# One dense quad in place of two, choices two steps later, and the tail's tiles from two lists

### Which function is being tuned?

```python
x = x + gnn(layernorm(x), adj, ...)
xf = layernorm(x).reshape(-1, 128)
idx = argmax(xf @ router_w.T + router_b, axis=-1)          # one expert of 32
h = relu(einsum('nd,ndh->nh', xf, W1[idx]) + b1[idx])       # 32 hidden
out = relu(einsum('nh,nhd->nd', h, W2[idx]) + b2[idx])
return x + out
```

### Which lines change?

One quad (the last) stays unsorted in place of two. The first choice comes at step 11 and not at step 9, and the loop makes 19 choices in place of 22, so 20 groups are left for the tail. They are not chosen one by one: `list_tiles` works out all tiles from a running sum over the experts, one list for three groups of full tiles (at the end of step 30), and one for the other 17 groups after the last sorted quad. The first three groups are loaded and prepared inside step 31 and worked on around the last quad's end. The tail has six row buffers in place of four. 12 of the 32 fill stores are issued by ScalarE's queue. The preparation of the dense quad's biases (`dense_setup`) moves from step 3 to the tail, after the third group's output. The rest of the dense pieces go one per group.

```diff
-FIRST_PICK = 9
-PICKS = QUADS - 1 - FIRST_PICK
-DENSE = 2
+FIRST_PICK = 11
+DENSE = 1
 SORTED = QUADS - DENSE
-LATE = -(-(SORTED * TOK // TILE + EXPERTS - 1 - TG * PICKS) // TG)
-LATE_BUFS = 4
-
-LOOPS = ((4, 7), (14, 29))
+
+
+PICKS = QUADS - 2 - FIRST_PICK
+EARLY = 3
+LISTED = -(-(SORTED * TOK // TILE + EXPERTS - 1 - TG * (PICKS + EARLY)) // TG)
+LATE = EARLY + LISTED
+LATE_BUFS = 6
+
+LOOPS = ((4, 9), (16, 29))
...
+        def late_buf(m):
+
+            return (m + 2) % LATE_BUFS
+
         def wait_rows(eng, n, late):
 
             if late:
-                eng.wait_ge(late_loaded[n.n % LATE_BUFS], 16 * TG * ((n.n - PICKS) // LATE_BUFS + 1))
+                m = n.n - PICKS
+                eng.wait_ge(late_loaded[late_buf(m)], 16 * TG * (m // LATE_BUFS + 1))
             else:
                 eng.wait_ge(rows_loaded[n.par], TG * n.loads())
 
         def rows_of(n, late):
 
-            return rows_in[:, n.n % LATE_BUFS if late else n.par, :, :]
+            return rows_in[:, late_buf(n.n - PICKS) if late else n.par, :, :]
 
         def pick_of(n, late):
 
-            return picks[:, n.n % LATE_BUFS if late else n.par, :]
+            return listed[:, n.n - PICKS, :] if late else picks[:, n.par, :]
+
+        def pass_pick(eng, n, late, passed):
+
+            if late:
+                eng.wait_ge(list_known, 1 if n.n - PICKS < EARLY else 2)
+                eng.sem_inc(passed, 1)
+            else:
+                pass_quad(eng, picked, n, passed)
...
+            for q in (SORTED - 3, SORTED - 2):
+                wait_scatter(sp, Quad(q))
+            for m in range(EARLY):
+                load_rows(late(m), True)
+            sp.wait_ge(last_known, 1)
+            sp.sem_inc(sp_passed, 1)
+            end_regs = [sp.alloc_register(f"sp_end{i}") for i in range(SP_ENDS // 2)]
+            for e in range(0, SP_ENDS, SP_ENDS // 2):
+                end_experts(sp, end_regs, range(e, e + SP_ENDS // 2))
+            wait_scatter(sp, Quad(SORTED - 1))
             sp.wait_ge(ended, 16 * EXPERTS)
-            for m in range(LATE):
-                n = Pick(PICKS + m)
-                wait_quad(sp, t_out_ok, last_user(n))
-                load_rows(n, True)
-            for d in range(DENSE):
-                sp.wait_ge(d_out_ok, d + 1)
-                sp.dma_start(out_v[SORTED + d], x_nat[:, dense_quad(d).par, :, :]).then_inc(d_stored, 16)
-            sp.wait_ge(d_stored, 16 * DENSE)
+            for m in range(EARLY, LATE):
+                wait_quad(sp, t_out_ok, last_user(m))
+                load_rows(late(m), True)
+            sp.wait_ge(d_out_ok, 1)
+            sp.dma_start(out_v[dense_quad.n], x_nat[:, dense_quad.par, :, :]).then_inc(d_stored, 16)
+            sp.wait_ge(d_stored, 16)
...
+                if q.n == QUADS - 1 and q.it is None:
+                    scatter_results(last_pick)
...
-            scatter_results(last_pick)
-            for m in range(LATE):
-                scatter_results(Pick(PICKS + m))
+            scatter_results(late(0))
+            end_norm(last_quad)
+            for m in range(1, LATE):
+                scatter_results(late(m))
...
+            turn_rows(late(0), turn_bank[late(0).par])
+            turn_rows(late(1), turn_bank[late(1).par])
+            hidden(late(0), hid_bank[late(0).par])
+            some_ends(0)
+            turn_rows(late(2), turn_bank[late(2).par])
+            hidden(late(1), hid_bank[late(1).par])
+            some_ends(1)
+            act.activation(d_w1.rearrange("p (e h) -> p e h", e=EXPERTS), w1b1[:, :, 0:HID], ACT.Copy).then_inc(d_w1_ok, 1)
+            hidden(late(2), hid_bank[late(2).par])
+            some_ends(2)
+            dense_normalize()
+            dense_piece(0)
+            dense_piece(1)
+            for m in range(EARLY, LATE + 1):
                 if m < LATE:
-                    turn_rows(n, bank[n.par])
-                if m > 0:
-                    hidden(n + (-1), bank[2 + (n + (-1)).par])
-                for d, step in pieces:
-                    dense_piece(d, step)
+                    turn_rows(late(m), turn_bank[late(m).par])
+                if m > EARLY:
+                    hidden(late(m - 1), hid_bank[late(m - 1).par])
+                dense_piece(m - EARLY + 2)
...
+            def list_tiles(groups, partial):
+
+                listed_op(dve.tensor_tensor(list_rest, next_tile[:], place[:], ALU.subtract))
+                listed_op(dve.tensor_scalar(list_units, list_rest, TILE_UNIT - 1.0 if partial else 0.0, None, ALU.add))
+                listed_op(dve.tensor_scalar(list_units, list_units, -TILE_UNIT, None, ALU.bitwise_and))
+                listed_op(dve.tensor_copy(tile_ends[:, 0, EXPERTS:2 * EXPERTS], list_units))
+                a = 0
+                for s in (1, 2, 4, 8, 16):
+                    listed_op(dve.tensor_tensor(tile_ends[:, 1 - a, EXPERTS:2 * EXPERTS],
+                                                tile_ends[:, a, EXPERTS:2 * EXPERTS],
+                                                tile_ends[:, a, EXPERTS - s:2 * EXPERTS - s], ALU.add))
+                    a = 1 - a
+                ends, starts = tile_ends[:, a, EXPERTS:2 * EXPERTS], tile_ends[:, a, EXPERTS - 1:2 * EXPERTS - 1]
+                listed_op(dve.tensor_scalar(list_own, ends, tile_no[:], None, ALU.is_gt))
+                listed_op(dve.scalar_tensor_tensor(out=list_own, in0=starts, scalar=tile_no[:], in1=list_own,
+                                                   op0=ALU.is_le, op1=ALU.mult))
+                listed_op(dve.scalar_tensor_tensor(out=list_value, in0=starts, scalar=tile_no[:], in1=next_tile[:],
+                                                   op0=ALU.subtract, op1=ALU.add))
+                listed_op(dve.tensor_tensor(list_value, list_value, list_own, ALU.mult))
+                dve.tensor_reduce(list_v[:], list_value, AX.X, ALU.add).then_inc(list_values, 1)
+                if not partial:
+                    listed_op(dve.scalar_tensor_tensor(out=list_gone, in0=starts, scalar=float(groups * TG * TILE_UNIT),
+                                                       in1=ends, op0=ALU.max, op1=ALU.min))
+                    listed_op(dve.tensor_tensor(list_gone, starts, list_gone, ALU.subtract))
+                    listed_op(dve.tensor_tensor(next_tile[:], next_tile[:], list_gone, ALU.add))
+
+            def keep_list(k, source, first, groups):
+
+                codes = list_codes[:, 0:groups * TG]
+                dve.wait_ge(list_turned, k)
+                listed_op(dve.tensor_scalar(codes, source[0:1, 0:groups * TG], -1.0, float(TOP), ALU.mult, ALU.add))
+                codes = codes.rearrange("p (m t) -> p m t", t=TG)
+                dve.tensor_scalar(listed[:, first:first + groups, 0:TG], codes, 12, RING - 1,
+                                  ALU.logical_shift_right, ALU.bitwise_and)
+                dve.tensor_scalar(listed[:, first:first + groups, TG:2 * TG], codes, EXPERTS - 1, None,
+                                  ALU.bitwise_and).then_inc(list_known, 1)
...
+                if ending:
+                    keep_list(1, bank[3], 0, EARLY)
...
+                if ending:
+                    give_slots(back)
+                    final_places()
+                    prepare(late(0), True)
...
+                if ending:
+                    prepare(late(1), True)
...
+                if q.n == QUADS - 2 and q.it is None:
+                    wait_quad(dve, places_ok, back)
+                    wait_quad(dve, pk_next, last_pick)
+                    list_tiles(EARLY, False)
 
             run_steps(dve, step)
 
 
-            prepare(Pick(PICKS), True)
-            for m in range(LATE + 2):
-                n = Pick(PICKS + m)
-                if m + 2 < LATE:
-                    pick(n + 2, True)
+            close(last_quad)
+            prepare(late(2), True)
+            row_stats(last_quad)
+            sum_logits(last_quad)
+            list_tiles(LISTED, True)
+            results(late(0), out_bank[late(0).par], True)
+            keep_list(2, bank[1], EARLY, LISTED)
+            results(late(1), out_bank[late(1).par], True)
+            choose(last_quad)
+            results(late(2), out_bank[late(2).par], True)
+            dense_setup()
+            prepare(late(EARLY), True)
+            for m in range(EARLY, LATE + 2):
                 if m + 1 < LATE:
-                    prepare(n + 1, True)
-                if m >= 2:
-                    results(n + (-2), bank[4 + n.par], True)
-                for d, step in dense_pieces(m) if m < LATE else []:
-                    if step == BLOCKS + 1:
-                        p = dense_quad(d).par
-                        dve.wait_ge(d_done, d + 1)
-                        dve.scalar_tensor_tensor(out=x_nat[:, p, :, :], in0=by_graph(bank[6]), scalar=0.0,
-                                                 in1=row[:, p, :, R_X:R_X + D], op0=ALU.max, op1=ALU.add
-                                                 ).then_inc(d_out_ok, 1)
```

(201 more changed lines are left out.)

141 lines of the change are left out of this document (54 added, 87 removed).

### What does the profiler show before the change?

One profiled execution on the slowest core, in us unless ns is written; L12 is line 12 of the kernel. 1 busy time (PEld: TensorE's weight loads), 2 busy tenths in 40 slices (PEclk: granted clock), 3 DMA queues, 4 the chain that ended last, 5 costly groups with the idle time before them and its releaser, 6 DMA issues.

```text
span 1006.8 us, 20300 instructions
## 1 busy us (share of the span) xinstructions
PE 912.8 (91%) x6140; PEld 793.0 (79%) x6140; DVE 713.9 (71%) x2370; ACT 475.5 (47%) x926; POOL 625.3 (62%) x696
## 2 busy tenths in 40 slices
PE   3899799999999999999999999999999998488771
PEld 3788788888888888888888888888888886366551
DVE  6367877777788777777777777777777777666640
ACT  3354244444445555555555555555555553233330
POOL 4545555555555776767777677777777775335555
PEclk9999899999999999999999999999999999597996
DMA  4104111111011111111111111111111112422220
GB/s 125 43 22 75 32 33 33 32 32 33 22 44 44 49 41 48 46 48 50 53 53 50 47 53 51 52 53 53 53 53 53 42 34 69 117 56 59 70 62 11
DMA packets 80140, 50.11 MB, mean 50 GB/s; under 512 B 15382, under 2 KB 76044, under 8 KB 79955
## 3 DMA queue, kind: packets, MB, share of 16 engines
q1 hardware_dynamic: 63682, 32.13, 12.0%
q0 software_dynamic: 9088, 16.16, 4.8%
q10 hardware_dynamic: 7314, 1.14, 0.9%
HBM read 30.65 MB, written 20.83 MB: 51 GB/s over the span
## 4 chain that ended last, share of the span: by engine, by line
PE 38%; POOL 16%; issue 15%; DVE 13%; ACT 6%; SPq 5%; DMA 4%; DVEq 1%; ACTq 0%; POOLq 0%
PE psum L1251 10%; PE psum L1253 8%; PE psum L1252 8%; PE psum L1261 4%; DVE work L1165 4%; POOL h_lo L631 3%; POOL work L636 3%; POOL sorted_rows L577 3%; DMA rows_in<-sorted_rows 3%; SPq L454 2%; PE psum L1291 2%; PE psum L1280 2%; PE psum L1371 2%; DVE work L1169 2%; ACT work L783 1%
## 5 line engine op out<-in xcount | busy, mean ns | idle before, releaser
L1251 PE MATMUL psum<-h_hi,wt_hi 128*128 128x256 f32 x832 | 249.1, 299 | 0.0
L1253 PE MATMUL psum<-h_hi,wt_lo 128*128 128x256 f32 x832 | 238.0, 286 | 0.0
L1252 PE MATMUL psum<-h_lo,wt_hi 128*128 128x256 f32 x832 | 237.6, 286 | 0.0
L587 POOL DMA_INDIRECT out<-t_out,ids x152 | 155.2, 1021 | 91.9 <-issue 49.7
L1251 PEld LDWEIGHTS psum<-h_hi,wt_hi 128*128 128x128 f32 x832 | 157.4, 189 | 6.7 <-issue 4.2
L1252 PEld LDWEIGHTS psum<-h_lo,wt_hi 128*128 128x128 f32 x832 | 157.2, 189 | 0.0
L1253 PEld LDWEIGHTS psum<-h_hi,wt_lo 128*128 128x128 f32 x832 | 157.1, 189 | 0.0
L577 POOL DMA_INDIRECT sorted_rows<-row,slot x120 | 120.0, 1000 | 38.3 <-issue 34.7
L626 POOL TENSOR_TENSOR h_lo<-h,h_hi 128x256 fp32r<-128x256 f32 x32 | 23.4, 731 | 138.0 <-ACT h_hi L778 138.0
L1251 PE MATMUL psum<-xnT_hi,wt_hi 128*128 128x512 f32 (+1 forms) x160 | 68.5, 428 | 4.5 <-POOL xnT_lo L620 2.8
L740 ACT ACTIVATE xnT<-psum 128x512 f32<-128x512 f32 x32 | 19.2, 598 | 102.1 <-PE psum L1261 102.1
(11 more groups left out here) (218 smaller groups left out, 2369.5 us busy)
## 6 DMA issues: line engine op xcount, KB each, us to landing
rows_in<-sorted_rows SPq DMA_DIRECT2D x152, 66.0 KB, 1.9
x_nat<-in_x SPq DMA_DIRECT2D x32, 256.0 KB, 3.0
adj_nat<-in_adj SPq DMA_DIRECT2D x32, 256.0 KB, 2.8
out<-t_out,ids POOLq DMA_INDIRECT x152, 2.5
sorted_rows<-fill_row SPq DMA_DIRECT2D x32, 66.0 KB, 1.6
sorted_rows<-row,slot POOLq DMA_INDIRECT x120, 2.3
work<-in_L_gnn_conv_w SPq DMA_DIRECT2D x1, 1088.0 KB
w1b<-in_L_ffn_W ACTq DMA_DIRECT2D x1, 512.0 KB
```

The source lines that it names most:

```text
L587: pool.indirect_dma_start(out=out_rows[:, :], out_offset=bass.IndirectOffsetOnAxis(ap=ids[:, n.par, t:t + 1].bitcast(u32), axis=0), in_=t_ ...
L1251: pe.matmul(dst, wh, hi, start=start, stop=False)
L1252: pe.matmul(dst, wh, lo, start=False, stop=False)
L1253: return pe.matmul(dst, wl, hi, start=False, stop=stop)
```

### How fast was the old version?

| | |
|---|---|
| median of three | 1009.69 us (1008.28 to 1011.28) |
| the profiled execution | 1008.6 us, its span 1006.8 us |
| TensorE busy | 912.8 us (91%) |
| VectorE busy | 713.9 us (71%) |
| GpSimd busy | 625.3 us (62%) |
| ScalarE busy | 475.5 us (47%) |

### Faster or slower?

Change in run time: -1.5%.

The kernel takes 994.42 us (median of four, 994.34 to 994.87) where the kernel before took 1008.99 us beside it (1008.09 to 1011.28): a ratio of 0.9853, with a 95% interval of 0.9835 to 0.9871. That is 14.6 us less. The profiled span went from 1006.8 to 993.1 us, 13.7 us less.

The account below looks back on a forecast made before the run. TensorE was taken to bound the kernel until the last step, then the tail at GpSimd's pace. Fourth output 897 us, 17 groups to 984, plus 5 and 8.5, given as about 996 us span, plus 2: 998 us, range 987 to 1008.

Parts of the forecast that it names:

- The loop from an output to its reload set 7 us a group: Tail: output, buffer reload, normalization, next output spaced groups 7.06 us apart; six buffers and no choice per group free it.
- GpSimd's 5.1 us a group is the floor: Tail: once the loop is freed, GpSimd's four scatters of 1.28 us set the pace; 17 groups would end at 984 us.
- The fourth group's output at 897 us: Tail: after a hole in which the first dense pieces wait for bias preparation, this output was put at 897 us.
- The preparation of the dense biases, put at 9 us: Tail, VectorE: some 29 small chained operations, near 9 us, now stand there and the first dense pieces wait for them.
- Two groups fewer in the loop, 5.5 us: Before the last step: two steps lose one group each, near 2.8 us of TensorE work, about 5.5 us less.
- Iterations with a dense piece at 6 us, 5 us in all: Tail: eight iterations carrying a dense piece go at about 6 us on TensorE, adding some 5 us.
- The last scatter to the end of the span, 8.5 us: End of the tail: 8.5 us from the last scatter to the end of the span.
- The way to the other side: Tail: dense iterations stay at 7 us, TensorE at half clock through the hole; last group 13 us later, 1011 us; slower 0.08.

### Why was the prediction right, and where its steps missed?

**Main cause.** The forecast was 998 us, range 987 to 1008, and faster at 0.85; measured 994.42 us, where the kernel before took 1008.99 us. The gain comes from the six row buffers in the tail. Put alone into the kernel before, they took it from 1009.35 us (timed beside it) to 987.12 us, 22.2 us less. Taken alone out of the changed kernel, they left it at 1019.80 us, 25.4 us above the changed kernel and 10.5 us above the kernel before. The rest of the change therefore cost 7.3 us with six buffers, and 10.5 us with four. That the number came out within 4 us is in part luck: the steps below missed on both sides.

**The loop from an output to its reload set 7 us a group: held.** With four buffers a group's rows are loaded only after the output four groups earlier has been added, and VectorE takes rows for a later group before it adds the next output. That dropping the choices would help to free this loop did not hold. With four buffers and the lists the groups still came 7.05 and 6.91 us apart; in the kernel before, outputs were 6.99 us apart with a choice between them and 7.05 us without one, as VectorE waited for rows that much longer. And with six buffers and every choice still made, 16 groups took 5.3 us each. That all 16 groups of the kernel before came 7.06 us apart was read from two of them: the first twelve distances were 7.2 us on average, and the last three 5.1 us.

**GpSimd's 5.1 us a group is the floor: held.** GpSimd stood idle for 18.61 us ahead of the fourth group's scatters (the hole, 877.41 to 896.02 us). The 17 groups after it took 87.6 us, 5.15 each, and their scatters ran to 983.66 us. The forecast had 984 us here and put 5 us for the dense pieces on top, so the agreement with 984 is partly luck: the fourth group's output came 2.5 us early, and its scatters started 1.55 us behind it, which the sum left out.

**The fourth group's output at 897 us: nearly.** It started at 894.47 us. The preparation of the dense biases, put at 9 us, took 9.6 us and stands in the hole. Right as it was, this term was only half weighed: with the preparation put back into step 3 the kernel took 990.65 us. Its move had relieved the loop of 6.23 us and made the hole 10.1 us longer. How 897 us was added up the forecast does not say.

**Two groups fewer in the loop, 5.5 us: mis-sized.** The forecast took the durations of the group's matmuls, 2.8 us. Steps 11 and 12 became 3.59 us shorter together, 1.8 us each. As work on TensorE the size was right: in these two steps it was busy 52.41 of 52.72 us before and 47.01 of 49.13 us after, 2.7 us less for each group. But its idle time grew from 0.31 to 2.12 us: part of the group's work had filled gaps in the step. What the forecast did not put into its sum was the 6.23 us of step 3, which the diff showed and where no row was read: moving the preparation of the dense biases out of step 3 was priced in the tail and put at nothing in the loop. The loop to the end of step 30 became 8.76 us shorter, where 5.5 us were forecast, and step 31 became 3.16 us longer.

**Iterations with a dense piece at 6 us, 5 us in all: missed.** The outputs started at 894.47, 899.15, 904.27 and 908.55 us, 4.7 us apart on average, so from the fourth group's output on these iterations stayed below GpSimd's 5.15 us and did not hold the scatters up. The first dense pieces stand ahead of that output; their products are 8.4 us of the chain that ended last between 879 and 894 us, inside the hole, and what the kernel would gain without them there was not run. The forecast's terms as written (984, 5 and 8.5 us) also add up to 997.5 us of span and not to 996.

**The last scatter to the end of the span, 8.5 us: nearly.** It was 9.4 us.

**The way to the other side** (dense iterations at 7 us and TensorE at half clock, 1011 us) did not come about: TensorE's granted clock was 0.50 (1.2 GHz, the lower of its two levels) between 850 and 880 us, with the engine busy 8.7, 6.3 and 0.7 of each 10 us, 0.75 on average in the next 10 us, and 1.00 from 890 to 920 us. Between 930 and 950 us it was 0.50 to 0.51 again, after 10 us with TensorE busy for 5.3; it was then busy throughout, and GpSimd's scatters went on at the same distance.

**What the forecast did not ask** is whether the groups should be in the tail at all. With the first choice back at step 9 the changed kernel took 986.27 us, 8.15 us less: two groups cost 3.5 us in the loop, and their absence made the part after step 31 11.9 us shorter. The later choices and the moved preparation account for 8.15 and 3.8 us of loss when each is undone alone. Their sum is more than the 7.3 us that the rest of the change cost. If the two losses add up, which no run shows, the lists, the early groups and the missing dense quad are together worth 4.7 us, an estimate from these three figures; that was not run by itself and stays open, as does undoing both losses together.

### What carries over to other kernels?

When a stage is paced by the loop from an output to the reload of its buffer, count that loop from the trace and try more buffers first, by themselves: here two more buffers alone gained 22.2 us, and the whole change, which has them too, 14.6 us. When work can be done in a loop that is bound by one engine or in a tail that is bound by another, price it at both places by what a step or an iteration gets longer, not by the durations of its instructions (1.8 against 5.1 us for a group here). A chain of small operations that stands in a busy loop may be cheaper there than in a short tail where the engine that sets the pace waits for it (6.23 against 10.1 us here).

### What was not expected of the hardware?

The chain of small operations that prepares the dense biases takes 9.0 us on VectorE in step 3 and 9.6 us in the tail. VectorE is busy only seven tenths of most of the loop's slices, and still the chain made step 3 longer by 6.23 us: idle time elsewhere in the step took up less than 3 us of it.

The same gate operation on VectorE takes 1.76 us in step 30 and 0.68 us in step 31, the last, in the changed kernel:

```profile
823.49 1.76 DVE L1285 SCALAR_TENSOR_TENSOR work<-work 128x512 f32<-128x512 f32 x1 [0.35 <-POOL work L665]
...
849.16 0.68 DVE L1285 SCALAR_TENSOR_TENSOR work<-work 128x512 f32<-128x512 f32 x1
```

The timeline of GpSimd beside them:

```profile
823.41 1.29 POOL L672 TENSOR_TENSOR att<-work,adjT 128x512 f32<-128x512 f32 x1
...
849.19 1.52 POOL L601 DMA_INDIRECT sorted_rows<-row,slot  x1 [0.16 <-issue]
```

In step 30 a tensor operation of GpSimd runs over its first 1.2 us; in step 31 only a scatter does, and that scatter takes 1.52 us in place of 0.97. In the kernel before the operation takes 1.75 to 1.78 us in the first 31 steps, and 0.69 us in the last, where GpSimd does nothing beside it. The Trainium skill states in SBUF — State Buffer, section "SBUF: two separate sides", that VectorE and GpSimd share a port pair as an exclusive lock: of a VectorE operation with two SBUF inputs and a GpSimd operation that reads SBUF, whichever starts first has it for the whole instruction, and the other is blocked. The trace agrees roughly in size: GpSimd's operation ran on for 1.21 us after VectorE's began, and VectorE's took 1.08 us longer. No run here changed this alone.
